# Attention and routed experts in one kernel: the result summed in memory by accumulating DMA

### What does this kernel compute?

```python
xn = layernorm(x)
# attention branch: a recurrence over time in log space
k = xn @ W_z.T + b_z
log_z, log_coeffs = -softplus(-k), -softplus(k)
log_values = concat([g_log(h0), log_z + g_log(xn @ W_h.T + b_h)])
a_star = pad(cumsum(log_coeffs, axis=-1))
log_h = a_star + cumlogsumexp(log_values - a_star, axis=1)
log_h = (log_h - log_h.mean()) / std(log_h, ddof=1)
attn = layernorm(exp(log_h)[:, 1:] + xn) * ln_w + ln_b
# expert branch: top 2 of 8, weights renormalised
w, sel = top_k(softmax(xn @ w_gate.T), 2);  w = w / w.sum()
ffn = sum over e of (silu(xn @ w1[e].T) * (xn @ w3[e].T)) @ w2[e].T * (weight of e)
return x + attn + ffn
```

### What does the change do?

x is copied to out by a DMA from DRAM to DRAM at the start. The rows that are stored for the gather carry the token's two weights behind their 256 values, so that each gathered tile brings its slots' weights with it; ACT scales y while it copies it from PSUM. POOL then adds the weighted rows to out by an indirect DMA with an add, and the rows of the attention branch by four plain DMAs with an add; each add to out waits until the one before it has landed. The load of the y rows, the weighted sum on DVE and the store at the end are gone, and so is the second load of x. POOL's eight rounds of four tiles are written out, and its index columns are used without a copy. The routing weights are computed right after the picks; the values for h0 ahead of the first gate. The last normalisation takes two operations for each tile of rows where it took more. Some attention pieces move by one tile, and each running maximum goes ahead of the low parts of its tile. The down product starts with the products of the high part. The first expert's weights are requested after a piece of x, no longer after the projections. Twelve filling products precede the last down product.

```diff
-SCRATCH = 2 * NTOK
+XD = D + 2
...
-        xre = U[:, :].rearrange("p (t d) -> p t d", d=D)
...
+        xrow = sb("xrow", [P, NT, XD])
+        xn = xrow[:, :, 0:D]
...
-            sp.wait_ge(s_large, 16)
+            sp.wait_ge(s_x[6], 16)
...
+            sp.dma_start(out[0:NTOK, :].rearrange("(a r) d -> a (r d)", a=P),
+                         x.rearrange("(a r) d -> a (r d)", a=P)).then_inc(s_fill, 16)
+            sp.wait_ge(s_xn, NT - 4)
+            sp.wait_ge(s_xo, 4)
+            sp.wait_ge(s_rw, 1)
             for g in range(4):
-                sp.wait_ge(s_xn, 3 * g + 3)
-                sp.wait_ge(s_xo, g + 1)
                 sp.dma_start(xn_dram[512 * g:512 * (g + 1), :].rearrange("(t p) d -> p t d", p=P),
-                             xn[:, 4 * g:4 * g + 4, :]).then_inc(s_xnd, 16)
+                             xrow[:, 4 * g:4 * g + 4, :]).then_inc(s_xnd, 16)
...
-            sp.wait_ge(s_p2, 4 * NT // 2)
-            for k, buf in ((0, U), (1, A)):
-                sp.wait_ge(s_rows, k + 1)
-                for g in range(4):
-                    sp.dma_start(buf[:, 1024 * g:1024 * (g + 1)].rearrange("p (t d) -> p t d", d=D),
-                                 y_dram[k * NTOK + 512 * g:k * NTOK + 512 * (g + 1), :]
-                                 .rearrange("(t p) d -> p t d", p=P)).then_inc(s_yl[k][g], 16)
-            for g in range(4):
-                sp.wait_ge(s_fin, g + 1)
-                sp.dma_start(out[512 * g:512 * (g + 1), :].rearrange("(t p) d -> p t d", p=P),
-                             xn[:, 4 * g:4 * g + 4, :]).then_inc(s_out, 16)
-            sp.wait_ge(s_out, 64)
...
-            pool.wait_ge(s_idx, 1)
             pool.wait_ge(s_xnd, 64)
-            def gather(j, k):
-                pool.tensor_copy(gcol[:, k:k + 1], gidx[:, ds(j, 1)]).then_inc(s_gc, 1)
-                hold(pool, s_gc, j + 1)
+            pool.wait_ge(s_gix, 1)
+            def gather(j):
+                if j >= DEEP:
+                    pool.wait_ge(s_xt, j - DEEP + 1)
+                    pool.wait_ge(s_ws, j - DEEP + 1)
+                k = j % DEEP
                 pool.indirect_dma_start(xg[:, k, :], None, xn_dram,
-                                        bass.IndirectOffsetOnAxis(gcol[:, k:k + 1], 0)).then_inc(s_gt[k], 16)
-            def scatter(j, k):
+                                        bass.IndirectOffsetOnAxis(gidx[:, j:j + 1], 0)).then_inc(s_gt[k], 16)
+            def rows_added(j, parts):
+                if j:
+                    pool.wait_ge(s_st, 16 * j)
+                if j == 0:
+                    pool.wait_ge(s_fill, 16)
+                if parts:
+                    pool.wait_ge(s_ab, 16 * parts)
+            def scatter(j, parts):
+                rows_added(j, parts)
                 pool.wait_ge(s_y, j + 2)
-                pool.tensor_copy(scol[:, k:k + 1], sidx[:, ds(j, 1)]).then_inc(s_sc, 1)
-                hold(pool, s_sc, j + 1)
-                pool.indirect_dma_start(y_dram, bass.IndirectOffsetOnAxis(scol[:, k:k + 1], 0),
-                                        ysb[:, k, :], None).then_inc(s_st[k], 16)
+                pool.indirect_dma_start(out, bass.IndirectOffsetOnAxis(sidx[:, j:j + 1], 0),
+                                        ysb[:, j % DEEP, :], None, compute_op=ALU.add).then_inc(s_st, 16)
+            def add_attention(j, m):
+                pool.wait_ge(s_p2, 4 * m + 4)
+                rows_added(j, m)
+                pool.dma_start(out[4 * m * P:4 * (m + 1) * P, :].rearrange("(t p) d -> p t d", p=P),
+                               xn[:, 4 * m:4 * m + 4, :], accum_op=ALU.add).then_inc(s_ab, 16)
 
...
+            for j in range(DEEP + 1):
+                gather(j)
+            pool.wait_ge(s_idx, 1)
             pool.wait_ge(s_ctl, 1)
             split_due(0, 0)
 
-            def tile(i, u, done=None):
+            def tile(i, u, done=None, parts=PARTS_OF_H):
 
                 j = LOOP * i + (1 + u)
-                if not isinstance(j, int) or j + DEEP < NTILES:
-                    pool.wait_ge(s_xt, j + 1)
-                    gather(j + DEEP, (1 + u) % DEEP)
-                scatter(j - 1, u)
+                if j + DEEP < NTILES:
+                    gather(j + DEEP)
+                scatter(j - 1, parts)
                 if done is None:
                     done = pool.value_load(plan[0:1, ds(j, 1)], min_val=0, max_val=PIECES * (E - 1))
                 return split_due(done, j)
 
-            def body(i):
+            added = 0
+            for i in range(8):
                 done = pool.value_load(plan[0:1, ds(LOOP * i + 1, 1)], min_val=0, max_val=PIECES * (E - 1))
                 for u in range(LOOP):
-                    done = tile(i, u, done)
-            with pool.Fori(0, 8) as i:
-                body(i)
+                    j = LOOP * i + 1 + u
+                    if j in (27, 29, 31):
+                        add_attention(j - 1, added)
+                        added += 1
+                    done = tile(i, u, done, added)
+            add_attention(SURE - 1, added)
 
             def drain(j):
                 if j + DEEP < NTILES:
                     pool.wait_ge(s_gt[j % DEEP], 16 * ((j + DEEP) // DEEP + 1))
-                pool.wait_ge(s_st[(j - 1) % DEEP], 16 * ((j - 1) // DEEP + 2))
 
             def end(used):
                 for k in range(DEEP):
                     pool.wait_ge(s_gt[k], 16 * len(range(k, SURE + DEEP, DEEP)))
-                    pool.wait_ge(s_st[k], 16 * len(range(k, SURE - 1, DEEP)) + 16)
-                pool.sem_inc(s_rows, 1)
-                pool.wait_ge(s_y, used + 1)
-                pool.tensor_copy(scol[:, DEEP:DEEP + 1], sidx[:, ds(used - 1, 1)]).then_inc(s_sc, 1)
-                hold(pool, s_sc, used)
-                pool.indirect_dma_start(y_dram, bass.IndirectOffsetOnAxis(scol[:, DEEP:DEEP + 1], 0),
-                                        hst[:, 0:D], None).then_inc(s_end, 16)
-                pool.wait_ge(s_end, 16)
-                pool.sem_inc(s_rows, 1)
+                pool.tensor_copy(scol[:, 0:1], sidx[:, ds(used - 1, 1)]).then_inc(s_sc, 1)
+                pool.wait_ge(s_sc, 1)
+                pool.wait_ge(s_ab, 16 * PARTS_OF_H)
+                whole = pool.value_load(tiles_whole[0:1, 0:1], min_val=SURE - 1, max_val=NTILES - 1)
+                hold(pool, s_st, whole * 16)
+                hold(pool, s_y, used + 1)
+                pool.indirect_dma_start(out, bass.IndirectOffsetOnAxis(scol[:, 0:1], 0),
+                                        hst[:, 0:D], None, compute_op=ALU.add).then_inc(s_st, 16)
+                hold(pool, s_st, 16 * used)
             tail(pool, tile, end, drain)
...
-            def y_copy(j, u, value):
+            def y_copy(j):
 
                 act.wait_ge(s_dn, j + 1)
-                act.wait_ge(s_st[u], value)
-                act.activation(ysb[:, u, :], y_ps, ACT.Copy).then_inc(s_y, 1)
+                act.wait_ge(s_ws, j + 1)
+                if j >= DEEP:
+                    act.wait_ge(s_st, 16 * (j - DEEP + 1))
+                act.activation(ysb[:, j % DEEP, :], y_ps, ACT.Copy, scale=wrow[:, j:j + 1]).then_inc(s_y, 1)
...
+                hot = hot2 if k else hot1
+                step(dve.scalar_tensor_tensor(te(hot), ramp, float(P), over_e(idx), ALU.subtract, ALU.is_equal))
                 if k == 0:
-                    step(dve.scalar_tensor_tensor(te(hot1), ramp, float(P), over_e(idx), ALU.subtract, ALU.is_equal))
                     step(dve.scalar_tensor_tensor(t_b, hot1, -BIG, logit, ALU.mult, ALU.add))
-            dve.tensor_tensor(w12[:, 0, :], m2, m1, ALU.subtract).then_inc(s_zin, 1)
-            ia, ib = idx8[:, 0:NT], idx8[:, NT:2 * NT]
-            dve.tensor_tensor(near[:, 0:NT], ia, ib, ALU.min)
-            step(dve.tensor_tensor(near[:, NT:2 * NT], ia, ib, ALU.max))
-            dve.scalar_tensor_tensor(te(hot1), ramp, float(P), over_e(near[:, 0:NT]), ALU.subtract, ALU.is_equal)
-            step(dve.scalar_tensor_tensor(te(hot2), ramp, float(P), over_e(near[:, NT:2 * NT]), ALU.subtract,
-                                          ALU.is_equal))
-            step(dve.tensor_tensor(pick, hot1, hot2, ALU.add))
-            dve.tensor_copy(pick_b[:, :], pick).then_inc(s_pick, 1)
-            dve.tensor_tensor(first_low[:, 0, :], ia, ib, ALU.is_le)
-            dve.tensor_tensor(first_low[:, 1, :], ia, ib, ALU.is_gt)
+            dve.tensor_tensor(pick_b[:, :], hot1, hot2, ALU.add).then_inc(s_pick, 1)
+            dve.wait_ge(s_zex, 1)
+            step(dve.tensor_scalar(w12[:, 0, :], w12[:, 1, :], 1.0, None, ALU.add))
+            step(dve.reciprocal(xrow[:, :, D], w12[:, 0, :]))
+            dve.tensor_tensor(xrow[:, :, D + 1], w12[:, 1, :], xrow[:, :, D], ALU.mult).then_inc(s_rw, 1)
 
...
             def last_norm(m):
-                rows = xn[:, 2 * m:2 * m + 2, :]
                 for t in range(2 * m, 2 * m + 2):
```

(155 more changed lines are left out.)

105 lines of the change are left out of this document (44 added, 61 removed).

### What did one profiled run look like?

How to read it: one execution, slowest core, us unless ns; L and a number is a source line. 1 busy time by engine, 2 the same in 40 slices (tenths; PEclk the granted TensorE clock), 3 DMA queues, 4 the chain that set the end, 5 groups by cost and what they waited for, 6 DMA issues and landing times.

```text
span 376.2 us, 6906 instructions
## 1 busy us (share of the span) xinstructions
PE 326.8 (87%) x1952; PEld 277.1 (74%) x1952; DVE 265.1 (70%) x479; ACT 216.4 (58%) x327; POOL 198.8 (53%) x212
## 2 busy tenths in 40 slices
PE   8997999839999999899999799999999698999400
PEld 8773555638887898798879698998999587888300
DVE  5378988898587759965899733465488957952166
ACT  2565998414889965897953279936723554233000
POOL 7500034086737777987788587637663856331200
PEclk9999989978999999999999899999999879999755
DMA  7795001043314321322143646412421001110379
GB/s 261 256 318 188 1 14 56 2 131 90 98 30 117 115 86 58 121 88 85 56 146 92 198 123 202 148 51 79 158 96 42 17 30 42 39 43 24 111 258 331
DMA packets 22012, 41.38 MB, mean 110 GB/s; under 512 B 2481, under 2 KB 15281, under 8 KB 21969
## 3 DMA queue, kind: packets, MB, share of 16 engines
q1 hardware_dynamic: 14784, 26.74, 22.5%
q0 software_dynamic: 3728, 10.10, 8.5%
q10 hardware_dynamic: 3456, 3.94, 3.2%
HBM read 31.60 MB, written 9.18 MB: 108 GB/s over the span
## 4 chain that ended last, share of the span: by engine, by line
PE 61%; DVE 20%; DMA 7%; ACT 6%; issue 4%; ACTq 1%; SPq 1%; DVEq 0%; POOL 0%; POOLq 0%
PE PS L1312 28%; PE PS L1327 16%; PE PS L1339 6%; PE PS L1206 5%; DMA small_sb<-small 2%; DVE xn L1059 2%; DMA y_dram<-hst,scol 2%; DMA raw<-w_tail 2%; DVE xn L1178 2%; ACT hT L588 2%; PE PS L1281 2%; DVE tmp L963 1%; DVE A L997 1%; DVE wbuf L778 1%; DVE hT L958 1%
## 5 line engine op out<-in xcount | busy, mean ns | idle before, releaser
L1312 PE MATMUL PS<-wbuf,xT 128*128 128x512 f32 (+1 forms) x648 | 151.3, 388 | 2.9 <-issue 2.3
L1312 PEld LDWEIGHTS PS<-wbuf,xT 128*128 128x128 f32 x648 | 119.9, 192 | 25.8 <-issue 5.2
L1327 PE MATMUL PS<-wbuf,hT 128*128 128x256 f32 x648 | 89.9, 294 | 2.5 <-DVE hT L958 2.4
L421 POOL TENSOR_TENSOR wbuf<-raw,wbuf x28 | 75.2, 2695 | 26.4 <-ACT wbuf L602 21.7
L1327 PEld LDWEIGHTS PS<-wbuf,hT 128*128 128x128 f32 x648 | 82.2, 195 | 4.8 <-issue 4.8
L958 DVE TENSOR_TENSOR hT<-PS,hT 128x768 fp32r<-128x768 f32 x36 | 34.4, 957 | 52.9 <-ACT hT L588 51.1
L402 POOL DMA_INDIRECT work<-xn_dram,gcol x39 | 42.7, 1095 | 29.9 <-POOL gcol L400 22.2
L593 ACT ACTIVATE tmp<-PS 128x512 f32<-128x512 f32 x72 | 32.0, 460 | 37.3 <-PE PS L1312 34.0
L410 POOL DMA_INDIRECT y_dram<-work,scol x35 | 38.5, 1100 | 27.5 <-POOL scol L408 25.2
L963 DVE TENSOR_TENSOR tmp<-tmp,PS 128x512 f32<-128x512 f32 x72 | 34.7, 514 | 24.0 <-ACT tmp L593 20.9
L1339 PE MATMUL PS<-ident,tmp 128*128 128x128 f32 x216 | 31.2, 283 | 13.9 <-DVE tmp L963 13.9
(11 more groups left out here) (196 smaller groups left out, 394.1 us busy)
## 6 DMA issues: line engine op xcount, KB each, us to landing
raw<-w_main SPq DMA_DIRECT2D x24, 544.0 KB
raw<-w_main SPq DMA_DIRECT2D x8, 416.0 KB
xn_dram<-xn SPq DMA_DIRECT2D x4, 512.0 KB, 8.6
U<-x ACTq DMA_DIRECT2D x2, 1024.0 KB
U<-y_dram SPq DMA_DIRECT2D x4, 512.0 KB, 7.0
A<-y_dram SPq DMA_DIRECT2D x4, 512.0 KB, 5.3
out<-xn SPq DMA_DIRECT2D x4, 512.0 KB, 3.5
xn<-x SPq DMA_DIRECT2D x4, 256.0 KB, 4.9
```

The lines of the kernel that those rows point to most:

```text
L421: pool.tensor_tensor(lo, raw[:, ds(part, WP)], hi.bitcast(fp32), ALU.subtract).then_inc(s_w, 1)
L1312: ins = pe.matmul(PS[:, at:at + cols], xT[:, slot, xpart, q * P:(q + 1) * P], wbuf[:, w, wpart, q * 2 * F + at:q * 2 * F + at + cols], sta ...
L1327: ins = pe.matmul(y_ps, hT[:, hpart, c * P:(c + 1) * P], wbuf[:, w, wpart, W13 + c * D:W13 + (c + 1) * D], start=(c == 0 and hpart == 0 an ...
```

### What were the times without the change?

| | before |
|---|---|
| time, median of 3 (lowest to highest) | 379.75 us (379.69 to 384.15) |
| profiled execution, its own time | 378.11 us |
| its span | 376.2 us |
| mean granted TensorE clock (share of full) | 0.943 |
| PE busy | 326.8 us (87%) |
| DVE busy | 265.1 us (70%) |
| ACT busy | 216.4 us (58%) |
| POOL busy | 198.8 us (53%) |
| chain that ended last, by engine | PE 61%, DVE 20%, DMA 7%, ACT 6%, issue 4% |
| queue of POOL's DMA (gathers, scatters) | 3,728 packets, 10.10 MB |
| HBM read, written | 31.60 MB, 9.18 MB |

### What happened to the run time?

Faster: a run takes 6.1% less time than it did.

| | before | after |
|---|---|---|
| time, median of 4 (lowest to highest) | 379.72 us (379.47 to 384.15) | 356.62 us (355.4 to 357.79) |
| profiled execution, its own time | 378.11 us | 357.79 us |
| its span | 376.2 us | 356.1 us |

The ratio after to before is 0.9393, with a 95% interval of 0.9343 to 0.9444: 23.1 us less. The forecast was 361 us, 19 us less. The profiled execution of after was the slowest of its four, so the two traces differ by only 20.1 us.

The account below looks back on a forecast made before the run. TensorE was taken to bound the kernel from 83 us to the last tile; gains elsewhere of 13.9 + 2 + 5.5 + 1.5 = 23 us, less 4 us for the adds, net 19 us, gave 361 us, range 350 to 373 us.

Parts of the forecast that it names:

- The chain behind the last scatter: At the end: loads of y, weighted sum on DVE and store, to 376.2 us; removing them gains 13.9 us.
- about 2 us go with it: At the end: last down product need not wait for the low part, index copy leaves the path; about 2 us.
- removed whole: At the end: all 13.9 us behind the last scatter go, as out is complete when the last add lands.
- The charge for the adds: At the end: serial adds, with attention adds in the row, probably start the last rows' add late; 4 us charged.
- The hole of 5.92 us on TensorE at 77 us: Ahead of tile 1's gate: DVE's routing-weight work idles TensorE; moving it to DVE's slack gains 5.5 us.
- The shorter pick chain and the earlier weight load: Two smaller changes, predicted to give about 1.5 us together.
- TensorE sets the pace from 83 us on: Tile loop to the last tile: down products 6.9 us apart with hardly a gap; the change does little to it.
- An add might take 8.1 us or more: Rival, from 83 us: 36 serial adds, not TensorE, set the pace; about 390 us; chance of slower 0.08.
- The forecast of 390 us: Rival's end time: 36 x 8.3 = 299 us of adds from 83 us, plus four attention adds of 7 us.

### Why the time fell, and where the prediction was right and wrong

The kernel went from 379.72 to 356.62 us for two main reasons: GpSimd (POOL) no longer holds up the tile loop, and the readback at the end is gone. Runs show each of them.

The first is POOL, which limited the kernel together with TensorE. Written out, its tile loop uses the index columns without a copy, so that each tile saves POOL two one-column copies and two waits for them. Such a copy takes 0.18 us when POOL has SBUF to itself, but up to 2.19 us in the kernel before, and 2.61 us in the kernel after with the copies put back, when DVE is in a long operation. With only these copies put back, the kernel after took 378.9 us where the unchanged one took 358.05: 20.9 us, nearly all that the change had gained. POOL was then occupied for 118.9 of the 120 us from 80 to 200 us, by work or by waits for its own copies, and set the pace. In two traces, the stretch from tile 2's up product to the last down product was 279.3 us with the copies and 265.3 us without: 7.7 us of the difference are TensorE's idle time, and 6.3 us are the same products at a lower granted clock (0.97 instead of 0.99). The 20.9 us overlap with the other terms and are not to be added to them: part pays for the adds, whose issue took POOL 1.6 us at the median where a plain scatter took 1.0. What the copies cost in the kernel before, with nothing else changed, was not measured.

The second is the end of the kernel. Without the load of the y rows and the weighted sum (rows missing in the result), the kernel before took 367.69 us, 12 to 14 us less.

Point by point, as the prediction had it:

- The chain behind the last scatter (13.9 us) is removed whole, about 2 us go with it, and the adds give back 4 us: 12 us net at the end. The direction was right and the size too high: from the last down product to the end the trace went from 22.7 to 14.1 us, 8.6 us. The step that missed is "removed whole". With the load and the sum taken out of the kernel before, that end still took 11.3 us, and its span went on for 6.9 us behind the landing of the last scatter. In the kernel after nothing that the profile names runs from the last DMA packet (before 351.4 us) until 356.1 us. In the kernel before POOL's last DMA was over at 362.3 us of 376.2; that such an ending was hidden there behind the load, the sum and the store fits these traces, but no run isolates it, and what it consists of was not found. The charge for the adds was about right: each add waits for the landing of the one before, so that the last was issued 5.2 us behind its y; with adds to separate targets in memory it was 0.8 us, and the end 4.7 us shorter.
- The hole of 5.92 us on TensorE at 77 us closes and gives 5.5 us. The trace shows 5.1 us. But it isn't a gain that stands alone: with the early weights alone the kernel before gained nothing, 386.09 us against 381.45. The hole closed there too, but tile 1 came 4.8 us later, with the granted clock at 0.71 instead of 1.00 from 35 to 45 us, and the stretch from tile 2 on grew from 269.4 to 279.0 us. With direct index columns and a written-out POOL loop beside the early weights it took 370.84 us against 378.14, and the stretch 265.3 us. So POOL was behind the longer stretch; it seems to have used the hole to catch up. The prediction put the hole down to DVE's work on the routing weights. Most of it was not work: the two long operations took 2.48 and 2.11 us while POOL computed, and 0.18 and 0.17 us at their new place, where POOL was idle.
- The shorter pick chain and the earlier weight load give 1.5 us. They gave nothing by tile 1's up product in the pair of traces compared (70.52 us before, 70.55 us after). Other traces with an unchanged start put it at 71.6 us for the kernel before and at 69.8 to 70.7 us for the kernel after, so that up to about 1 us may be theirs. The rank products started 2.7 us earlier (31.16 us instead of 33.91), but TensorE then waited 1.0 us for ACT, and its granted clock from 45 to 55 us was 0.66 instead of 0.83.
- TensorE sets the pace from 83 us on, one tile in 6.9 us, and the change does little to that pace. This step failed. From tile 2's up product to the last down product the trace shows 6.3 us less (269.4 us before, 263.1 us after), and two more traces with the same loop 4.1 and 2.4 us less. The 6.9 us are of tiles like the last ones, where TensorE has no attention products; over the 34 tiles of this stretch the mean was 7.9 us. The prediction counted POOL's copies only where the last one lay on the path, and did not ask how full POOL was with them: 88.1 us busy and 18.7 us behind its own copies, 106.8 of the 120 us from 80 to 200 us, could be read before.
- An add might take 8.1 us or more, and 36 of them in a row would set the pace. It did not happen: the adds that the chain of waits shows landed in 3.7 and 3.9 us. The 3.7 to 8.1 us that the prediction held against them, median 6.7, were landings of the loads of y at the end and of the one scatter beside them. The forecast of 390 us for this case does not add up either: 83 us, 299 us of row adds and four attention adds of 7 us make 410 us. But the row does set the end. With the attention pieces and their adds one tile later the kernel took 363.65 us instead of 358.05, though TensorE was through at 340.2 us, 1.8 us earlier than in the kernel after. The Trainium skill says in "DMA: Bandwidth & Descriptors", section "Rules for kernel authors", that an accumulating DMA reads its destination and writes it later with nothing holding the bytes in between, so that the earlier DMA's semaphore has to be waited for. The kernel keeps that rule; no run here tried to break it, and its price at the end is the 4.7 us above.

So it was in part luck that 361 us came near: the sum had two errors that partly cancel, too much at the end and nothing for the loop. The down product's new order alone gave 378.95 against 381.45 us, a ratio of 0.9954 (0.9905 to 1.0003), not told from nothing.

### What carries over to other kernels?

Before a hole on the pacing engine is counted as a gain, add up for each other engine its busy time and its waits on its own results in the stretch behind: here POOL, at 107 of 120 us, left nothing of a hole of 5.9 us. Small bookkeeping operations on the engine that issues DMAs can be worth removing, even when hardly any wait of TensorE points at them. A short operation with a long duration is worth a look at what the other engine was doing. Where results are accumulated in memory, the adds to one target form a row with its own length; what enters it late, like the attention adds here, comes out at the very end.

### What did the runs show of the hardware?

- In these rows POOL and DVE take turns at operations whose operands lie in SBUF. The timeline with the index copies put back:

```profile
164.63 2.92 POOL L431 TENSOR_TENSOR wbuf<-raw,wbuf  x1
164.68 5.03 DVE L992 TENSOR_TENSOR_SCAN U<-tmp,U 128x1024 f32<-128x1024 f32 x1
...
167.07 2.61 POOL L392 COPY gcol<-gidx 128x1 uint32<-128x1 uint32 x1
```

The scan takes 2.3 us elsewhere and 5.03 here, behind POOL's operation; the one-column copy, 0.18 us at its fastest, ends with the scan, at 169.7 us. So a tiny copy costs what is left of DVE's operation. The same the other way round, in the kernel after:

```profile
92.55 3.10 POOL L424 TENSOR_TENSOR wbuf<-raw,wbuf  x1
92.72 2.95 DVE L1067 SCALAR_TENSOR_TENSOR wrow<-work,first_pick 128x1 f32<-128x1 f32 x1
```

DVE's one-column weight operation (0.20 us at its fastest) ends with POOL's at 95.7 us. The Trainium skill, "GPSIMD Engine Reference", section "Key points", says that POOL shares its SBUF interfaces with VectorE and contends with it when VectorE has two SBUF inputs or one of its 2-port modes; these rows agree, as the scan and the weight operation each read two tiles in SBUF. In the kernel before two 16-column operations of DVE took 2.48 and 2.11 us beside POOL's, and 0.18 and 0.17 us where POOL was idle.
- An indirect DMA that adds took 1.56 us on POOL's side at the least, a plain one 1.0 us. From issue to landing an add took 3.6 to 3.9 us where the traces show it. The last add took 3.6 us with adds to separate targets, the last plain scatter without the readback 2.4 us.
- A plain scatter of 128 KB with no loads beside it landed in 2.4 us; with 2 MB of loads beside it in 7.2 us.
- When the last DMA was one of POOL's, the span went on for 3.9 to 6.9 us behind its landing or last packet. With the last wait moved to SyncE it was 1 us less. The cause was not found.
- The clock that TensorE was granted early on moved with the schedule: from 35 to 45 us it was 1.00 in before and 0.71 with the early weights alone, between the two levels of 2.4 and 1.2 GHz, and 24 projections took 13.4 us instead of 10.5. In the 10 us ahead of that TensorE had been busy for 7.4 us in before and for 6.6 us with the early weights; what sets the fall was not settled. Later, behind a wait of 2.96 us for POOL (kernel after with the index copies put back), TensorE's next 18 products took 6.75 us instead of 4.10, at a granted clock of 0.57.
